# Gated attention in two passes: a second quarter split in hi and lo, the scaling of probabilities moved from POOL to ACT, and longer lags

## The chip, the core and the metric

The kernel runs on one core of a Trainium2 chip. The time is device microseconds of one execution, and it is compared as the median over runs. PE is the matmul engine, PEld its weight loads, DVE the vector engine, ACT the activation engine, POOL the GpSimd engine, SP the engine whose queue issues the DMAs.

## The reference

x is 16 images of 64 x 64 tokens with 512 channels, f32. With C = 512 and K = 128:

```python
g = groupnorm(x, 32 groups)            # over tokens and channels of a group
q = g @ Wq.T + bq
attn = softmax(q @ Mk.T, over the 4096 tokens of an image)
attn = attn / (1e-9 + attn.sum(over the 128 columns))
out = attn @ Mv.T + bv
out = (out - mean) * rsqrt(var + 1e-5) * gamma + beta   # per channel, all images
y = x + leaky(out + g, 0.2)            # leaky slope 0.2
```

## The kernel before

A tile is 512 tokens, 2048 floats per partition, one transfer of 1 MB; there are 128 tiles (NS), eight to an image (SB); an image is a "batch" b below. Wq, Mk and the group norm are folded: the logits of a tile are four products, one for each quarter of 128 channels, of the transposed x (`ring`) with weights `ATs` that ACT scales with the image's `rstd`.

The first pass computes attn for all tiles, spills it, and sums what the batch norm needs. It is software-pipelined by hand: step s works on tile s - LAG for each stage, and each engine has one program in which the stages of a step follow in a fixed order, with semaphores between engines. There are NS + LAG_GRAM + 1 steps. In a step:

- SP stores attn of tile s - 20 (LAG_NORM) and loads x of tile s + 3 into `stage`.
- PE makes 16 transposes of tile s (L468), then the logits of tile s - 10 (LAG_LOGITS): three quarters in plain f32 (L499, each matmul gives two records), then the last quarter (XSPLIT = 1) as three f32r products of hi and lo parts (L506: hi x hi, hi x lo, lo x hi). Then it turns the probabilities of tile s - 19 (L524) and adds tile s - 21 to a gram product (L531).
- ACT does the exp of tile s - 11 (L685), copies the transposes of tile s to `ring` (L698, two halves), in step 8b+9 scales the weights (L707, and the hi part of the split quarter L709), computes the factors `fscale` once a batch (L718), makes attn_hi of tile s - 20 (L732) and x_hi of tile s - 9 (L739, LAG_XSPLIT).
- POOL computes the guess for rstd in step 8b+9 (L360), adds attn to `attn_acc` (L368), makes attn_lo (L374), in step 8b+9 A_lo (L379), scales the probabilities of tile s - 18 with `fscale` (L386, LAG_PROBS), and makes x_lo (L392). For the last eight tiles the scaling is ACT's (L724).
- DVE normalizes the turned probabilities (L881 to L893), in step 8b+9 waits for POOL's guess and computes rstd (L851 to L857), sums the batch's weights once (wsum, L906), takes statistics of the ring (L915, four) and the row maxima of the logits (L922).

Once an image there are small products on PE: gmean and gvar in step 8b+8, the shift in step 8b+10 (L483) ahead of that step's logits. The steps from 128 on have no transposes: the drain. When the logits have ended too, what is left of the pipeline is the tail, with the batch-norm constants behind it. The second pass (128 tiles again) reads x and attn back and writes y; the change doesn't touch it.

In PE's program the split part of the logits is:

```python
pe.wait_ge(x_lo_ready, n + 1)
for c in range(XSPLIT):
    for w, v in ((0, 0), (0, 1), (1, 0)):
        mm = pe.matmul(bank, A_hl[:, par, w, c, :], x_hl[:, n % 3, v, c, :], start=False, ...)
```

Of the kernel before, what the change touches and what calls it, by code (L numbers as in the profile page):

```python
# [8 lines left out]
ALU = mybir.AluOpType  # L9
ACT = mybir.ActivationFunctionType  # L10
# [6 lines left out]
GROUPS = 32  # L17


LAG_XSPLIT = 9  # L20
LAG_LOGITS = 10
LAG_EXP = 11
LAG_PROBS = 18
LAG_TURN = 19
LAG_NORM = 20
LAG_GRAM = 21
XSPLIT = 1
STAGE = 3
SOFT = 11
ATTN_SLOTS = 3  # L30
# [8 lines left out]
def gated_attention_kernel(nc, x, Wq, bq, Mk, Mv, bv, gamma, beta, out):  # L39
    B, H, W_, C = x.shape  # L40
# [4 lines left out]
    SB = TOK // ST  # L45
    NS = B * SB
# [10 lines left out]
    with ExitStack() as ctx:  # L57
# [42 lines left out]
        fscale = sb("fscale", [P, 2, SB])  # L100
# [16 lines left out]
        with ExitStack() as first:  # L117
# [3 lines left out]
            soft = sb1("soft", [P, SOFT, ST])  # L121
# [81 lines left out]
        fscale_ready = sem("fscale_ready")  # L203
        probs_ready = sem("probs_ready")
# [54 lines left out]
        def tile_at(s, lag):  # L259

            return s - lag if 0 <= s - lag < NS else None
# [6 lines left out]
        def logit_bank(n):  # L268

            late = n + LAG_LOGITS - NS - 2  # L270
            return ps[:, 0, :] if late >= 0 and late % 2 == 0 else ps[:, 4, :]
# [12 lines left out]
        def _(sp):  # L284
# [10 lines left out]
            for s in range(STEPS):  # L295
# [5 lines left out]
                if n < NS:  # L301
                    sp.wait_ge(xt_ready, 2 * (n - STAGE + 1))
                    sp.dma_start(stage[:, n % STAGE, :], x_st[n]).then_inc(x_loaded[n % STAGE], 16)
                n = tile_at(s, LAG_LOGITS)
                if n is not None and n >= NS - X_SLOTS:
# [31 lines left out]
        @block.gpsimd  # L337
        def _(pool):
            pool.memset(ident[:, :], 0.0).then_inc(ident_zeroed, 1)
            pool.memset(gavg[:, :], 1.0 / GC).then_inc(ident_zeroed, 1)  # L340
            pool.memset(ones[:, :], 1.0).then_inc(consts_ready, 1)
            pool.memset(half_neg[:, :], -0.5).then_inc(consts_ready, 1)
            pool.wait_ge(ident_zeroed, 2)
            pool.affine_select(out=ident[:, :], in_=ident[:, :], compare_op=ALU.not_equal, fill=1.0, base=0,
                               pattern=[[-1, P]], channel_multiplier=1).then_inc(consts_ready, 1)

            gv = gavg[:, :].rearrange("p (g c) -> p g c", c=GC)
            pool.affine_select(out=gv, in_=gv, compare_op=ALU.is_ge, fill=0.0, base=0,
                               pattern=[[-GC, P // GC], [0, GC]], channel_multiplier=1).then_inc(gavg_lower, 1)
            pool.wait_ge(gavg_lower, 1)  # L350
            pool.affine_select(out=gv, in_=gv, compare_op=ALU.is_ge, fill=0.0, base=GC - 1,
                               pattern=[[GC, P // GC], [0, GC]], channel_multiplier=-1).then_inc(consts_ready, 1)
            pool.memset(attn_acc[:, :], 0.0).then_inc(acc_zeroed, 1)
            pool.wait_ge(acc_zeroed, 1)

            for s in range(STEPS):
                b = batch_at(s, 2)
                if b is not None:
                    pool.wait_ge(var_e_ready, b + 1)
                    pool.tensor_tensor(guess[:, :], var_e[:, b, :], half_neg[:, :], ALU.pow).then_inc(guess_ready, 1)  # L360

                n = tile_at(s, LAG_NORM)
                if n is not None:
                    q = n % ATTN_SLOTS
                    pool.wait_ge(attn_ready, n + 1)
                    if n >= 1:
                        pool.wait_ge(attn_added, n)
                    pool.tensor_tensor(attn_acc[:, :], attn_acc[:, :], attn[:, q, :], ALU.add).then_inc(attn_added, 1)  # L368
                    if n < NS - SB or n % 2 == 0:
                        pool.wait_ge(attn_hi_ready, n + 1)  # L370
                        if n > NS - SB:
                            pool.wait_ge(attn_lo_ready, n)
                        hl = attn_hl[:, n % 2, :, :, :]
                        pool.tensor_tensor(hl[:, :, 1, :], attn[:, q, :].rearrange("p (t k) -> p t k", t=4),  # L374
                                           hl[:, :, 0, :], ALU.subtract).then_inc(attn_lo_ready, 1)

                if b is not None:
                    pool.wait_ge(weights_scaled, b + 1)
                    pool.tensor_tensor(A_hl[:, b % 2, 1, :, :], ATs[:, b % 2, CH - XSPLIT:CH, :], A_hl[:, b % 2, 0, :, :],  # L379
                                       ALU.subtract).then_inc(weights_lo, 1)  # L380

                n = tile_at(s, LAG_PROBS)
                if n is not None and n < NS - SB:
                    q = n % SOFT
                    pool.wait_ge(fscale_ready, n // SB + 1)
                    pool.tensor_scalar(soft[:, q, :], soft[:, q, :], fscale[:, n // SB % 2, n % SB:n % SB + 1], 1.0, ALU.mult,  # L386
                                       ALU.mult).then_inc(probs_ready, 1)

                n = tile_at(s, LAG_XSPLIT)
                if n is not None:  # L390
                    pool.wait_ge(x_hi_ready, n + 1)
                    pool.tensor_tensor(x_hl[:, n % 3, 1, :, :].rearrange("p c n -> p (c n)"),  # L392
                                       ring[:, n % X_SLOTS, (CH - XSPLIT) * ST:CH * ST],
                                       x_hl[:, n % 3, 0, :, :].rearrange("p c n -> p (c n)"), ALU.subtract)\
                        .then_inc(x_lo_ready, 1)

            pool.wait_ge(bn_sbuf, 5)
            pool.tensor_tensor(guess[:, :], var_b[:, :], half_neg[:, :], ALU.pow).then_inc(bn_guess, 1)

            def spread_rstd(b):  # L400

                if b >= 1:
                    pool.wait_ge(r_psum, b)
                for c in range(CM):
                    ins = pool.tensor_scalar(rdiag[:, c, :], ident[:, :], rstd[:, b, CM + c:CM + c + 1], 1.0, ALU.mult, ALU.mult)
                ins.then_inc(rdiag_ready, 1)

            pool.wait_ge(rstd_ready, B)
            spread_rstd(0)
            for i in range(NS):  # L410
                b = i // SB
                pool.wait_ge(x2_loaded[i % X_SLOTS], loads(x2_loaded, i))
                if i % SB == 0:
                    pool.wait_ge(r_bc_ready, b + 1)
                if i >= 2:
                    pool.wait_ge(tok_summed[1], i - 1)
                xt = ring[:, i % X_SLOTS, :].rearrange("p (t c) -> p t c", t=4)[:, :, CC:C]
                pool.tensor_tensor(xr[:, i % 2, :, :], xt, r_bc[:, b % 2, :].unsqueeze(1).to_broadcast([P, 4, CC]),  # L418
                                   ALU.mult).then_inc(xr_ready, 1)
                if i % SB == 0 and b + 1 < B:  # L420
                    spread_rstd(b + 1)

        @block.tensor
        def _(pe):
# [28 lines left out]
            for s in range(STEPS):  # L453
# [31 lines left out]

                n = tile_at(s, LAG_LOGITS)
                if n is not None:
# [26 lines left out]

                n = tile_at(s, LAG_TURN)
                if n is not None:
# [160 lines left out]
        def _(act):  # L677
            for s in range(STEPS):
                n = tile_at(s, LAG_EXP)
                if n is not None:  # L680
                    b, g, q = n // SB, n % SB, n % SOFT
# [20 lines left out]
                if b is not None:  # L702
# [5 lines left out]
                    for c in range(XSPLIT):  # L708
                        ins = act.activation(A_hl[:, b % 2, 0, c, :], AT[:, CH - XSPLIT + c, :], ACT.Identity,  # L709
                                             scale=rstd[:, b, CH - XSPLIT + c:CH - XSPLIT + c + 1])  # L710
                    ins.then_inc(weights_scaled, 1)

                n = tile_at(s, LAG_PROBS)
                if n is not None and n % SB == 0:
                    b = n // SB
                    act.wait_ge(einv_ready, b + 1)
                    act.wait_ge(wexp_ready, b + 1)
                    act.activation(fscale[:, b % 2, :], wexp[:, b % 2, :], ACT.Identity, scale=einv[:, b % 2:b % 2 + 1])\  # L718
                       .then_inc(fscale_ready, 1)
                if n is not None and n >= NS - SB:  # L720
                    q = n % SOFT
                    act.wait_ge(fscale_ready, B)
                    act.wait_ge(probs_ready, n)
                    act.activation(soft[:, q, :], soft[:, q, :], ACT.Identity, scale=fscale[:, (B - 1) % 2, n % SB:n % SB + 1])\  # L724
                       .then_inc(probs_ready, 1)

                n = tile_at(s, LAG_NORM)
# [6 lines left out]

                n = tile_at(s, LAG_XSPLIT)
                if n is not None:
# [34 lines left out]
            def leaky(i, h):  # L771
# [13 lines left out]
                           scale=0.0).then_inc(Trow_zeroed, 1)  # L785
# [23 lines left out]
        def _(dve):  # L809
# [52 lines left out]
            for s in range(STEPS):  # L862
# [2 lines left out]
                if s == 9:  # L865
                    setup2()

                n = tile_at(s, LAG_PROBS)
                if n is not None and n % SB == 0:
                    b = n // SB  # L870
                    dve.wait_ge(nmax_ready, SB * (b + 1))
# [4 lines left out]
                n = tile_at(s, LAG_NORM)  # L876
                if n is not None:
                    q = n % ATTN_SLOTS
# [20 lines left out]
                b = batch_at(s, 2)  # L899
                if b is not None:  # L900
                    group_rstd(b)
                n = tile_at(s, LAG_PROBS)
                if n is not None and n % SB == 0:
                    b = n // SB
                    dve.wait_ge(wexp_ready, b + 1)
# [11 lines left out]

                n = tile_at(s, LAG_LOGITS)
                if n is not None:
# [21 lines left out]
                n = tile_at(s, LAG_NORM)  # L941
# [151 lines left out]
```

## Time and profile before

| what | value |
|---|---|
| median of 3 runs | 1635.76 us (1634.16 to 1636.63) |
| profiled execution: its own time | 1635.28 us |
| its span | 1633.4 us |
| PE busy in the span | 1578.5 us, 97% |
| DVE busy | 1227.4 us, 75% |
| ACT busy | 940.3 us, 58% |
| POOL busy | 902.4 us, 55% |
| first pass, with drain and tail | to about 845 us |

The shares are means over stages: in the first 800 us POOL is busy over seven tenths of the time and in the second pass three to four tenths. What a change is worth is read in the stage that it touches: which engine has no idle time there, and which wait ends last. The timeline gives each instruction, or a run of equal ones, with its start, its length and the idle time of the engine ahead of it; differences of starts say what an instruction occupies, which is less than its length where the next one starts before it has ended.

### The profile page before, as it was taken

The page shows a single profiled execution, that of the slowest core. Times are in us where ns is not written, and L with a number is a line of the kernel's source. Part 1 is how long each engine was busy: PE and PEld are TensorE (multiplying, and loading weights), DVE is VectorE, ACT ScalarE, POOL GpSimd, SP SyncE. Part 2 cuts the span into 40 slices and gives each one's busy share as a digit, 9 for nine tenths or more (in the row PEclk, how much of TensorE's full clock was granted, in tenths as well). Part 3 has the DMA queues.
Part 4 walks back from the last instruction along what each step waited for, and adds up shares of the span by engine and source line. Part 5 has one row for each costly group of instructions (what it writes and reads, how often), then busy time and mean ns, then how long its engine had stood idle before and what let it go on. Part 6 is the DMA issues. An engine that isn't in the chain of part 4 may idle for free.

```text
span 1633.4 us, 27913 instructions
## 1 busy us (share of the span) xinstructions
PE 1578.5 (97%) x10008; PEld 1271.5 (78%) x10008; DVE 1227.4 (75%) x2321; ACT 940.3 (58%) x1580; POOL 902.4 (55%) x705
## 2 busy tenths in 40 slices
PE   6999999999999999999879999999999999999997
PEld 6677777777777777776558888888888888888886
DVE  6688888888888888886647767677777667776776
ACT  5666666666666666665425555555555555555554
POOL 0267777777777777778833344334433444344332
PEclk9999999999999999999859999999999999999999
DMA  9656666666665666565626999999999999999995
GB/s 350 208 212 218 224 210 211 224 214 217 215 225 205 218 222 219 208 218 204 228 84 211 391 384 390 392 390 396 391 390 391 390 392 390 395 390 390 391 388 208
DMA packets 94056, 473.42 MB, mean 290 GB/s; under 512 B 10320, under 2 KB 11360, under 8 KB 44768
## 3 DMA queue, kind: packets, MB, share of 16 engines
q1 hardware_dynamic: 93920, 471.65, 77.5%
q8 instruction: 81, 1.33, 0.3%
q14 instruction: 55, 0.45, 0.1%
HBM read 303.83 MB, written 167.77 MB: 289 GB/s over the span
## 4 chain that ended last, share of the span: by engine, by line
PE 93%; issue 2%; DVE 2%; POOL 1%; DMA 1%; ACT 1%; SPq 0%; POOLq 0%; DVEq 0%; ACTq 0%
PE ps L499 20%; PE ps L468 13%; PE ps L632 8%; PE ps L616 7%; PE ps L506 5%; PE ps L604 5%; PE ps L605 4%; PE ps L607 4%; PE ps L606 4%; PE ps L635 4%; PE ps L636 4%; PE ps L637 4%; PE ps L592 3%; PE ps L531 3%; PE ps L524 3%
## 5 line engine op out<-in xcount | busy, mean ns | idle before, releaser
L418 POOL TENSOR_TENSOR stage<-ring,r_bc 128x1024 f32<-128x1024 f32 x128 | 305.3, 2385 | 460.6 <-DVE ps L1035 454.7
L915 DVE BATCH_NORM_STATS2 bnst<-ring 128x6 f32<-128x512 f32 x512 | 316.1, 680 | 56.3 <-ACT ring L698 56.2
L499 PE MATMUL ps<-ring,ATs 128*128 128x512 f32 x768 | 354.0, 597 | 0.6 <-ACT soft L685 0.5
L1035 DVE TENSOR_TENSOR ps<-ps,stage 128x512 f32<-128x512 f32 x256 | 177.8, 694 | 224.9 <-PE ps L607 222.5
L774 ACT ACTIVATE ps<-ps 128x512 f32<-128x512 f32 x256 | 149.0, 582 | 310.3 <-DVE ps L1035 310.3
L1041 DVE TENSOR_TENSOR ring<-ps,ring 128x1024 f32<-128x1024 f32 x256 | 300.4, 1215 | 3.6 <-ACT ps L774 3.6
L698 ACT ACTIVATE ring<-ps 128x1024 f32<-128x1024 f32 x256 | 248.0, 1020 | 54.7 <-PE ps L468 54.4
L468 PE MATMUL ps<-ident,stage 128*128 128x128 f32 x2048 | 246.7, 274 | 10.5 <-DMA stage<-in_x_dram 9.3
L468 PEld LDWEIGHTS ps<-ident,stage 128*128 128x128 f32 x2048 | 228.5, 141 | 12.6 <-issue 5.8
L499 PEld LDWEIGHTS ps<-ring,ATs 128*128 128x128 f32 x768 | 136.0, 190 | 124.0 <-issue 122.4
L768 ACT ACTIVATE stage<-ps,Tcol,rstd 128x512 f32<-128x512 f32 x256 | 199.3, 778 | 47.0 <-PE ps L637 46.6
L368 POOL TENSOR_TENSOR attn_acc<-attn_acc,attn 128x512 f32<-128x512 f32 x128 | 163.2, 1275 | 100.8 <-DVE attn L893 100.8
L685 ACT ACTIVATE soft<-ps,nmax 128x512 f32<-128x512 f32 x128 | 88.0, 688 | 224.2 <-DVE nmax L922 224.2
L374 POOL TENSOR_TENSOR attn_hl<-attn,attn_hl 128x512 fp32r<-128x512 f32 x124 | 159.0, 1282 | 68.7 <-ACT attn_hl L732 68.4
L392 POOL TENSOR_TENSOR x_hl<-ring,x_hl 128x512 fp32r<-128x512 f32 x128 | 165.9, 1296 | 27.3 <-ACT x_hl L739 27.2
L632 PE MATMUL ps<-ident,ring 128*128 128x128 f32 x1024 | 157.2, 276 | 12.7 <-issue 0.3
L604 PE MATMUL ps<-Wt_hi,attnT_hi 128*128 128x256 f32 x512 | 158.5, 310 | 2.0 <-DVE ring L1041 2.0
L506 PE MATMUL ps<-x_hl,A_hl 128*128 128x512 f32 x384 | 158.8, 521 | 0.4 <-POOL x_hl L392 0.4
L616 PE MATMUL ps<-ident,stage 128*128 128x128 f32 x1024 | 153.6, 272 | 0.0
L605 PE MATMUL ps<-Wt_lo,attnT_hi 128*128 128x256 f32 x512 | 144.4, 282 | 0.0
L606 PE MATMUL ps<-Wt_hi,attnT_lo 128*128 128x256 f32 x512 | 143.5, 280 | 0.0
L607 PE MATMUL ps<-Trow,neg_ones 128*128 128x256 f32 x512 | 143.5, 280 | 0.0
(147 smaller groups left out, 2691.4 us busy)
## 6 DMA issues: line engine op xcount, KB each, us to landing
stage<-in_x_dram SPq DMA_DIRECT2D x128, 1024.0 KB, 5.1
ring<-in_x_dram SPq DMA_DIRECT2D x128, 1024.0 KB, 9.9
out_dram<-ring SPq DMA_DIRECT2D x128, 1024.0 KB, 7.4
attn_spill<-attn SPq DMA_DIRECT2D x128, 256.0 KB, 2.2
attn<-attn_spill SPq DMA_DIRECT2D x128, 256.0 KB, 10.0
ring<-in_L_conv_Wq_dram SPq DMA_DIRECT2D x1, 1024.0 KB, 8.4
ring<-in_L_conv_Mk_dram SPq DMA_DIRECT2D x1, 256.0 KB, 5.2
ring<-in_L_conv_Mv_dram SPq DMA_DIRECT2D x1, 256.0 KB, 4.2
```

The lines of the kernel that those rows point to most:

```text
L418: pool.tensor_tensor(xr[:, i % 2, :, :], xt, r_bc[:, b % 2, :].unsqueeze(1).to_broadcast([P, 4, CC]), ALU.mult).then_inc(xr_ready, 1)
L468: mm = pe.transpose(xtb[:, c, t * P:(t + 1) * P], xs[:, s % STAGE, t, c * P:(c + 1) * P], ident[:, :])
L499: pe.matmul(bank, ATs[:, par, c, :], ring[:, n % X_SLOTS, c * ST:(c + 1) * ST], start=(c == 0), stop=False, skip_group_check=True)
L506: mm = pe.matmul(bank, A_hl[:, par, w, c, :], x_hl[:, n % 3, v, c, :], start=False, stop=(c == XSPLIT - 1 and w == 1), skip_group_check=True)
L604: pe.matmul(bank, attnT_hi[:, i % 3, tok], Wt_hi[:, :], start=(t == 0), stop=False, skip_group_check=True)
L605: pe.matmul(bank, attnT_hi[:, i % 3, tok], Wt_lo[:, :], start=False, stop=False, skip_group_check=True)
L606: pe.matmul(bank, attnT_lo[:, i % 3, tok], Wt_hi[:, :], start=False, stop=False, skip_group_check=True)
L616: mm = pe.transpose(half_b[:, h, 0, t, c * P:(c + 1) * P], zs[:, i % 2, c, (2 * h + t) * P:(2 * h + t + 1) * P], ident[:, :])
L632: pe.matmul(q_b[:, c, t * P:(t + 1) * P], xt, ident[:, :], is_transpose=True, start=(t == 0), stop=False, skip_group_check=True)
L698: act.activation(ring[:, s % X_SLOTS, 2 * h * ST:2 * (h + 1) * ST].rearrange("p (c n) -> p c n", c=2), xtb[:, 2 * h:2 * h + 2, :], ACT.Cop ...
L915: ins = dve.bn_stats(bnst[:, s // SB % 2, c, s % SB, :], ring[:, s % X_SLOTS, c * ST:(c + 1) * ST])
L1041: dve.tensor_tensor(xh, half_b[:, h, :, :, :].rearrange("p f t c -> p t f c"), xh, ALU.add).then_inc(y_ready[h], 1)
```

## The change

XSPLIT goes from 1 to 2: two quarters of the logits' products are split in hi and lo and two stay plain f32. x_hl and A_hl get twice the columns, ACT's x_hi and POOL's x_lo work on 1024 columns instead of 512, A_lo on 256 instead of 128, and ACT makes two hi parts of the weights in step 8b+9. The scaling of the probabilities leaves POOL; ACT does it for all tiles, between the weights and attn_hi. The lags of split, logits and exp grow by one step; the factors, which had the lag of the scaling, get a lag of their own that grows by one (LAG_SCALE = 19), and scaling, turn, norm and gram grow by two.

```diff
-LAG_XSPLIT = 9
-LAG_LOGITS = 10
-LAG_EXP = 11
-LAG_PROBS = 18
-LAG_TURN = 19
-LAG_NORM = 20
-LAG_GRAM = 21
-XSPLIT = 1
+LAG_XSPLIT = 10
+LAG_LOGITS = 11
+LAG_EXP = 12
+LAG_SCALE = 19
+LAG_PROBS = 20
+LAG_TURN = 21
+LAG_NORM = 22
+LAG_GRAM = 23
+XSPLIT = 2
...
-                n = tile_at(s, LAG_PROBS)
-                if n is not None and n < NS - SB:
-                    q = n % SOFT
-                    pool.wait_ge(fscale_ready, n // SB + 1)
-                    pool.tensor_scalar(soft[:, q, :], soft[:, q, :], fscale[:, n // SB % 2, n % SB:n % SB + 1], 1.0, ALU.mult,
-                                       ALU.mult).then_inc(probs_ready, 1)
-
...
-                n = tile_at(s, LAG_PROBS)
+                n = tile_at(s, LAG_SCALE)
                 if n is not None and n % SB == 0:
                     b = n // SB
                     act.wait_ge(einv_ready, b + 1)
                     act.wait_ge(wexp_ready, b + 1)
                     act.activation(fscale[:, b % 2, :], wexp[:, b % 2, :], ACT.Identity, scale=einv[:, b % 2:b % 2 + 1])\
                        .then_inc(fscale_ready, 1)
-                if n is not None and n >= NS - SB:
+                n = tile_at(s, LAG_PROBS)
+                if n is not None:
                     q = n % SOFT
-                    act.wait_ge(fscale_ready, B)
-                    act.wait_ge(probs_ready, n)
-                    act.activation(soft[:, q, :], soft[:, q, :], ACT.Identity, scale=fscale[:, (B - 1) % 2, n % SB:n % SB + 1])\
+                    act.wait_ge(fscale_ready, n // SB + 1)
+                    act.activation(soft[:, q, :], soft[:, q, :], ACT.Identity, scale=fscale[:, n // SB % 2, n % SB:n % SB + 1])\
                        .then_inc(probs_ready, 1)
```

On DVE the two stages that prepare the factors (L873 and L906) take LAG_SCALE for LAG_PROBS.

## Rows read from the trace of the kernel before

**Rows 1.** Busy time by stretch: us, PE, PEld, DVE, ACT, POOL, clock, DMA, GB/s

```profile
300.00:400.00 100.00, 100.00 (x577) 74.26 (x576) 85.15 (x204) 65.25 (x113) 75.97 (x70) 1.00 0.62 216
```

**Rows 2.** Timeline of PE, one regular step: start, length, instruction, count

```profile
404.20 1.91 PE L468 MATMUL ps<-ident,stage 128*128 128x128 f32 x16
405.95 2.74 PE L499 MATMUL ps<-ring,ATs 128*128 128x512 f32 x6
...
409.22 0.60 PE L524 MATMUL ps<-ident,soft 128*128 128x128 f32 x4
...
410.13 1.91 PE L468 MATMUL ps<-ident,stage 128*128 128x128 f32 x16
```

**Rows 3.** Timeline of POOL behind the last transposes, in brackets idle time before

```profile
753.88 1.28 POOL L368 TENSOR_TENSOR attn_acc<-attn_acc,attn 128x512 f32<-128x512 f32 x1 [1.77 <-DVE attn L893]
...
795.12 1.30 POOL L392 TENSOR_TENSOR x_hl<-ring,x_hl 128x512 fp32r<-128x512 f32 x1
...
802.13 1.27 POOL L374 TENSOR_TENSOR attn_hl<-attn,attn_hl 128x512 fp32r<-128x512 f32 x1 [0.61 <-ACT attn_hl L732]
```

**Rows 4.** Timeline of PE's weight loads in that step

```profile
408.10 0.19 PEld L506 LDWEIGHTS ps<-x_hl,A_hl 128*128 128x128 f32 x1 [0.24 <-issue]
```

**Rows 5.** Groups by line: count, busy us, mean ns, idle before

```profile
L418 POOL TENSOR_TENSOR stage<-ring,r_bc 128x1024 f32<-128x1024 f32 x128 | 305.3, 2385 | 460.6 <-DVE ps L1035 454.7 <-ACT r_bc L751 5.8
L698 ACT ACTIVATE ring<-ps 128x1024 f32<-128x1024 f32 x256 | 248.0, 1020 | 54.7 <-PE ps L468 54.4
L392 POOL TENSOR_TENSOR x_hl<-ring,x_hl 128x512 fp32r<-128x512 f32 x128 | 165.9, 1296 | 27.3 <-ACT x_hl L739 27.2
...
L379 POOL TENSOR_TENSOR A_hl<-ATs,A_hl 128x128 fp32r<-128x128 f32 x16 | 7.4, 462 | 5.4 <-ACT A_hl L709 5.4
...
L724 ACT ACTIVATE soft<-soft,fscale 128x512 f32<-128x512 f32 x8 | 5.7, 708 | 0.0
```

**Rows 6.** Timeline of ACT, a regular step and step 73 (8b+9)

```profile
405.33 1.94 ACT L698 ACTIVATE ring<-ps 128x1024 f32<-128x1024 f32 x2 [0.34 <-PE ps L468]
...
419.41 1.27 ACT L707 ACTIVATE ATs<-AT,rstd 128x128 f32<-128x128 f32 x4
420.58 0.39 ACT L709 ACTIVATE A_hl<-AT,rstd 128x128 fp32r<-128x128 f32 x1
```

**Rows 7.** Timeline of POOL, step 73

```profile
417.25 1.02 POOL L360 TENSOR_TENSOR guess<-var_e,half_neg 128x4 f32<-128x4 f32 x1
...
421.57 1.28 POOL L374 TENSOR_TENSOR attn_hl<-attn,attn_hl 128x512 fp32r<-128x512 f32 x1 [2.06 <-ACT attn_hl L732]
422.81 0.46 POOL L379 TENSOR_TENSOR A_hl<-ATs,A_hl 128x128 fp32r<-128x128 f32 x1
...
423.90 1.29 POOL L392 TENSOR_TENSOR x_hl<-ring,x_hl 128x512 fp32r<-128x512 f32 x1
```

**Rows 8.** Timeline of DVE, step 73, the rstd that waited for the guess

```profile
418.70 0.16 DVE L857 SCALAR_TENSOR_TENSOR rstd<-ps,guess 128x4 f32<-128x4 f32 x1
```

**Rows 9.** Timeline of PE, step 74 (8b+10)

```profile
422.39 1.91 PE L468 MATMUL ps<-ident,stage 128*128 128x128 f32 x16
...
424.95 1.96 PE L499 MATMUL ps<-ring,ATs 128*128 128x512 f32 x4
```

**Rows 10.** Timeline of PE, end of step 127 and the last logits

```profile
750.26 0.60 PE L524 MATMUL ps<-ident,soft 128*128 128x128 f32 x4
...
796.48 0.95 PE L506 MATMUL ps<-x_hl,A_hl 128*128 128x512 f32 x3
797.27 0.60 PE L524 MATMUL ps<-ident,soft 128*128 128x128 f32 x4
```

**Rows 11.** Timeline of ACT in the fill, step 9

```profile
41.50 1.28 ACT L707 ACTIVATE ATs<-AT,rstd 128x128 f32<-128x128 f32 x4 [0.98 <-DVE rstd L857]
```

**Rows 12.** Timeline of PE in the fill, the start of step 12

```profile
51.84 1.36 PE L468 MATMUL ps<-ident,stage 128*128 128x128 f32 x11
```

**Rows 13.** Timeline of DVE, step 74, the sum over the batch's weights

```profile
424.29 0.92 DVE L906 SCALAR_TENSOR_TENSOR wsum<-wexp,esum 128x8 f32<-128x8 f32 x1
```

More of the change, by code:

```diff
@@ L866, in _ @@
                     setup2()
-                n = tile_at(s, LAG_PROBS)
+                n = tile_at(s, LAG_SCALE)
                 if n is not None and n % SB == 0:
@@ L901, in _ @@
                     group_rstd(b)
-                n = tile_at(s, LAG_PROBS)
+                n = tile_at(s, LAG_SCALE)
                 if n is not None and n % SB == 0:
```

## The prediction, made before the changed kernel was run

> **What bounds the kernel now.** I read first the busy time by stretch: in the first pass PE is busy for all of 100 us, DVE for 85, POOL for 76, ACT for 65 [rows 1]. Then PE's instructions in order: 16 transposes, six records of three plain f32 matmuls (L499), three split ones (L506), four transposes of probabilities (L524), the gram product, and the next step's transposes without a gap, 410.13 - 404.20 = 5.93 us a step [rows 2]. So in the steps with transposes 0.1 us taken from PE is worth 0.1 us a step, as long as the other engines deliver in time. Behind the last transposes POOL is the one without idle time, as in the steps that end with x_lo at 795.12 [rows 3], and sets the pace. These are two stages with two limits, and the change helps one and burdens the other.
>
> **What PE saves in a step.** The f32 records start at 405.95 and, for the sixth, at 408.10 (the weight load for the matmul after it stands there) [rows 2, 4]: (408.10 - 405.95)/5 = 0.43 each, 0.858 for the two of a quarter. The six end at 408.52; the three split matmuls fill the time to L524 at 409.22: 0.70, or 0.232 each [rows 2]. One more split quarter costs 3 x 0.232 and removes 0.858: 0.162 us a tile. The transposes (1.75) and turn and gram (0.91 from L524 to the next L468) stay. A regular step becomes 5.77.
>
> **What POOL and ACT get.** x_lo goes from 512 to 1024 columns. Such an instruction isn't in the first pass; a line through 462 ns at 128 columns and 1296 at 512 gives 2.17 ns a column and 2.41 us. Bounds: 2.385 (another product of 1024 columns) and 2 x 1.296 = 2.59 [rows 5]. I take 2.41, nearest to the row of equal width; the next instruction starts 0.05 before its end, so it occupies 2.36. A_lo goes to 256 columns: 0.46 to 0.92, by the same line 0.74 (0.69 occupied). POOL loses the scaling (0.65 occupied). ACT gets that scaling, 0.708 long and 0.62 to the next start, and an x_hi of 1024 columns, about the 1.02 of the ring copy of that width [rows 5], 0.95 occupied (0.43 more); six weight instructions a batch instead of five, (420.58 - 419.41)/4 = 0.29 each [rows 6]. None of this costs anything in a regular step: ACT holds 0.65 x 5.93 + 0.62 + 0.43 = 4.9 us of 5.77, POOL 1.24 + 1.24 + 2.36 = 4.84, DVE is unchanged. Replayed from the transposes' start: ring copies end at 3.0 (405.33 and 1.94 long [rows 6]), scaling 3.6, attn_hi 4.2, attn_lo on POOL 4.3 to 5.5, x_lo 5.5 to 7.9, which is 2.1 in the next step; PE wants it after transposes and four f32 records, at 1.75 + 1.72 = 3.47. The cover is 1.3 us. ACT is free at 5.1, ahead of the row maxima that the exp needs, and PE wants the exp only behind the next transposes. The lags move no wait onto SP's queue: loads still wait for the transposes and spills for attn. A copy into the ring waits for logits of the step before, which PE has issued ahead of the transposes that it copies.
>
> **Where the cover is gone: once a batch.** In step 8b+9 POOL must first compute the guess, DVE's rstd waits for that, and ACT scales the weights from rstd. Before, guess ran 417.25 to 418.27, rstd ended at 418.86, the weights stood on ACT from 419.41, then attn_hi; on POOL attn_lo 421.57, A_lo, scaling, x_lo 423.90 to 425.19 [rows 6 to 8]. PE wanted that x_lo at 424.95 + 2.57 = 427.52 [rows 9], 2.3 us later. After the change, with t from the transposes of step 8b+8, which now lasts 6.16: attn_lo 4.28, x_lo 5.52 to 7.93, guess to 8.90, rstd (0.6 as before) to 9.50, weights 9.54 (six, to 11.29), scaling on ACT to 11.91, attn_hi done 12.54, attn_lo 12.62 to 13.86, A_lo to 14.55, x_lo to 16.96. Step 8b+10 starts at 6.16 + 5.78 = 11.94, so this is 5.02 into it. PE reaches it after transposes, shift (together 424.95 - 422.39 = 2.56) and four f32 records (1.72), at 4.28 [rows 9]. It waits 0.74, plus 0.05 to start and 0.1 because the first weight load wasn't made ahead (0.79 for three split matmuls that had waited, 796.48 to 797.27 [rows 10], against 0.70): 0.89. Exp of that step ends 2.2 into the next, under its 2.56, and POOL has caught up one step later, 2.4 against 3.47. Batches 2 to 14 (steps 25 to 121) do this: 13 x 0.89 = 11.6 us. With the bounds of x_lo (counted twice in the chain) and of A_lo it is 0.55 to 1.45 each, 7 to 19 us.
>
> **Fill.** The logits start a step later. In step 10 only transposes and the shift stand on PE; then the six weights from 41.50 [rows 11] end at 43.25, the copies of tile 10 at 45.1, x_hi at 46.1, x_lo at 48.6, and PE ends the first split logits (1.49 after a wait) at 50.2, where it started step 12 at 51.84 [rows 12]: -1.6. Both then have the steps 12 to 127 ahead, 116 logits each: -116 x 0.162 = -18.8. Two turns and grams move behind step 127: -2 x 0.91 = -1.8. With the stalls step 127 ends 1.6 + 18.8 + 1.8 - 11.6 = 10.6 us earlier.
>
> **Drain.** Before, step 127 ended at 750.26 + 0.91 = 751.17 and the last x_lo at 795.12 + 1.30 = 796.42 [rows 3, 10]: 45.3 later. After: attn_acc starts 2.71 behind that end as before (753.88 [rows 3]), attn_lo and x_lo follow to 7.6, guess 8.6, rstd 9.2, weights 10.95, scaling 11.6, attn_hi 12.2, attn_lo 13.5, A_lo 14.2, x_lo of tile 119 at 16.6. Eight more tiles (one more than before, as the split lags one step more) at 1.24 + 1.24 + 2.36 = 4.84, and 0.2 where the factors of the batch delay attn_hi: 55.6. That is +10.3.
>
> **Tail.** Behind the last x_lo come three more split matmuls (0.7), and one tile more is left to normalize. Before, attn_lo of tile 118 started 802.13 - 796.42 = 5.7 behind it [rows 3]; now tile 117 goes first, its attn_hi behind exp, factors and one scaling ends at 6.3, its attn_lo runs to 7.65, attn_acc of 118 to 8.9. From there all is the same: +3.2. The second pass isn't touched.
>
> **The sum**: -1.6 - 18.8 - 1.8 + 11.6 + 10.3 + 3.2 = +2.9 on the profiled run's own 1635.28 (span 1633.40 and 1.88 around it; 0.5 under the median of 1635.76): 1638.2, I say 1638. The unknown costs alone give 1633 to 1648.
>
> **A lock between POOL and DVE.** wsum on DVE, eight columns from two SBUF operands, took 0.92 us in this batch, from 424.29 to 425.21, and POOL's x_lo of that time ended at 425.19 [rows 7, 13]. The Trainium skill (SBUF — State Buffer, "SBUF: two separate sides") says that GpSimd and a DVE instruction with two SBUF inputs share a port pair by an exclusive lock held for the whole instruction; by that rule x_lo twice as long holds wsum longer, which speaks against the change, and the trace agrees in this one place. In my replay wsum is ready 1.9 into step 8b+11 and x_lo ends at 2.4, so it is held 0.5, no more than now, and the sum stays. If attn_acc, queued behind x_lo, goes first as well, factors and row maxima come 1.1 later and the exp ends 1.9 into the next step instead of ahead of 1.75: 0.15 x 14, 1640.
>
> **The rivals.** Slower: POOL's x_lo costs twice the old one, 2.59; two in the chain and a dearer A_lo make each stall 1.45, nine in the drain 1.6 more: 1647. It decides from about 2.45 on; the line through two widths and the row of 1024 columns speak against, that this row has other operands and no neighbour on DVE speaks for it. With the hold of wsum 0.35. Faster: the batch's chain is shorter than I replay it, because attn_hi comes as early as before, and PE's stall goes: 1638 - 11.6 = 1626.6. For it speaks that the engines overlap the ends of their instructions, which a replay counts coarsely; against, that each link stands in the rows. 0.22. That the change doesn't do what it says, split matmuls being no cheaper in a row of six than f32: 1638 + 18.8 = 1657; the rows show only rows of three, 0.03. My own case, no change that can be told, takes 0.38, and 0.02 go to a drain that is shorter than replayed.
>
> **How the numbers follow.** About 0.2% (3.3 us) is what a measurement of this kernel can tell from no change: 1632.5 to 1639.0. Faster 0.22 + 0.02 = 0.24, same 0.38, slower 0.35 + 0.03 = 0.38. The likeliest case's own range is 1633 to 1639, and 1638 lies near its upper end. For 8 in 10 I reach from 1627.5 (into the faster rival) to 1647.5 (the slower one).
>
> **What would show it.** Right: regular steps of 5.77 us on PE; a wait of PE L506 for POOL's x_lo, once a batch, 0.9 us in 13 steps 8b+10; POOL repeating every 4.8 us behind the last transposes; x_lo at 2.4 us; the last x_lo at about 796 again. Wrong: waits for exp or for the scaling in regular steps (ACT too full), no wait in steps 8b+10, a step other than 5.77, or a drain whose steps cost what they did.

## The result, and the profile after

The changed kernel takes 1641.8 us (median of 6 runs, 1641.0 to 1642.55) against 1634.25 for the kernel before (6 runs, 1634.03 to 1636.63): ratio 1.0042, 95% interval 1.0032 to 1.0053. It is slower, by 0.42%. The forecast, 1638 and no change that can be told, lies 3.8 us under that; its range held the time, its likeliest case did not come. The profiled execution took 1642.55, its span is 1640.7.

In line numbers after the change the transposes are L462, the plain f32 matmuls L493, the split ones L500, turn and gram L518 and L525, x_lo L386, guess L361, attn_lo L375, the scaling L718, attn_hi L726, wsum L900.

Busy time by stretch after, the same 100 us as in [rows 1], then the drain:

```profile
300.00:400.00 100.00, 98.88 (x585) 76.79 (x584) 86.39 (x204) 83.19 (x132) 83.52 (x55) 1.00 0.64 220
...
760.00:800.00 40.00, 34.93 (x143) 22.60 (x144) 18.51 (x54) 23.55 (x42) 39.44 (x25) 0.96 0.70 237
```

PE is no longer busy all the time in the first pass, ACT went from 65 to 83, POOL from 76 to 84, and in the drain POOL is busy for 39.4 of 40 us. Who waited for whom on PE after (total us, times, longest):

```profile
PE ps L500 <- POOL x_hl L386: 14.2, 21, 3.5
...
PE ps L518 <- ACT soft L718: 2.2, 1, 2.2
```

Before there was one such wait, of 0.4 us. Now the wait for x_lo comes 21 times. This is PE in steps 65 and 66 (8b+9 and 8b+10) after, which answers to [rows 2, 9]:

```profile
363.47 1.91 PE L462 MATMUL ps<-ident,stage 128*128 128x128 f32 x16
365.22 1.88 PE L493 MATMUL ps<-ring,ATs 128*128 128x512 f32 x4
366.53 1.96 PE L500 MATMUL ps<-x_hl,A_hl 128*128 128x512 f32 x6
...
369.25 1.91 PE L462 MATMUL ps<-ident,stage 128*128 128x128 f32 x16
371.00 0.95 PE L477 MATMUL ps<-shift,AT 128*128 128x1 f32 x8
371.81 1.96 PE L493 MATMUL ps<-ring,ATs 128*128 128x512 f32 x4
374.35 1.66 PE L500 MATMUL ps<-x_hl,A_hl 128*128 128x512 f32 x6 [0.57 <-POOL x_hl L386]
375.84 0.60 PE L518 MATMUL ps<-ident,soft 128*128 128x128 f32 x4
...
376.75 0.49 PE L462 MATMUL ps<-ident,stage 128*128 128x128 f32 x3
```

Step 65 lasts 369.25 - 363.47 = 5.78, step 66 376.75 - 369.25 = 7.50 where 6.67 would do without the wait (step 8b+10 has that length in e2 and f1 below, which lack it): 0.83. POOL and ACT of the same batch, which answer to [rows 6, 7]:

```profile
362.85 2.41 POOL L386 TENSOR_TENSOR x_hl<-ring,x_hl 128x1024 fp32r<-128x1024 f32 x1
365.21 1.02 POOL L361 TENSOR_TENSOR guess<-var_e,half_neg 128x4 f32<-128x4 f32 x1
366.20 1.28 POOL L369 TENSOR_TENSOR attn_acc<-attn_acc,attn 128x512 f32<-128x512 f32 x1
369.96 1.28 POOL L375 TENSOR_TENSOR attn_hl<-attn,attn_hl 128x512 fp32r<-128x512 f32 x1 [2.47 <-ACT attn_hl L726]
371.20 0.73 POOL L380 TENSOR_TENSOR A_hl<-ATs,A_hl 128x256 fp32r<-128x256 f32 x1
371.89 2.40 POOL L386 TENSOR_TENSOR x_hl<-ring,x_hl 128x1024 fp32r<-128x1024 f32 x1
```

```profile
366.88 1.28 ACT L701 ACTIVATE ATs<-AT,rstd 128x128 f32<-128x128 f32 x4 [0.34 <-DVE rstd L851]
368.06 0.68 ACT L703 ACTIVATE A_hl<-AT,rstd 128x128 fp32r<-128x128 f32 x2
368.65 0.71 ACT L718 ACTIVATE soft<-soft,fscale 128x512 f32<-128x512 f32 x1
369.27 0.61 ACT L726 ACTIVATE attn_hl<-attn 128x512 fp32r<-128x512 f32 x1
```

The chain is there link by link. POOL stands idle for 2.47 us in its middle, waiting for attn_hi, and then needs x_lo finished at 374.29 for a PE that reached it at 373.5.

Where the 7.3 us of the two profiled executions lie, cut at the start of the transposes of steps 10 and 12, at the end of step 127, at the end of the last x_lo and at the first matmul behind the constants (PE L563 before, L557 after):

| stretch | before | after | difference | forecast |
|---|---|---|---|---|
| to step 10 | 40.32 | 41.92 | +1.6 | 0 |
| steps 10 and 11 (fill) | 11.52 | 10.63 | -0.9 | -1.6 |
| steps 12 to 127 | 699.33 | 692.85 | -6.5 | -9.0 |
| drain, to the last x_lo | 45.25 | 55.82 | +10.6 | +10.3 |
| tail and constants | 48.30 | 51.33 | +3.0 | +3.2 |
| second pass | 788.68 | 788.15 | -0.5 | 0 |

The ends of these stretches in the trace after, PE and then POOL:

```profile
41.92 1.97 PE L462 MATMUL ps<-ident,stage 128*128 128x128 f32 x16 [0.92 <-DVE bias L818]
...
46.01 3.40 PE L462 MATMUL ps<-ident,stage 128*128 128x128 f32 x16 [1.33 <-ACT ring L692]
...
52.55 0.71 PE L462 MATMUL ps<-ident,stage 128*128 128x128 f32 x5
...
744.49 0.60 PE L518 MATMUL ps<-ident,soft 128*128 128x128 f32 x4
...
852.55 0.69 PE L557 MATMUL ps<-ident,MvT 128*128 128x128 f32 x2 [3.92 <-DVE MvT L990]
```

```profile
794.00 2.40 POOL L386 TENSOR_TENSOR x_hl<-ring,x_hl 128x1024 fp32r<-128x1024 f32 x1
796.32 1.32 POOL L369 TENSOR_TENSOR attn_acc<-attn_acc,attn 128x512 f32<-128x512 f32 x1
797.58 1.31 POOL L375 TENSOR_TENSOR attn_hl<-attn,attn_hl 128x512 fp32r<-128x512 f32 x1
798.82 2.40 POOL L386 TENSOR_TENSOR x_hl<-ring,x_hl 128x1024 fp32r<-128x1024 f32 x1
```

A drain step is 798.82 - 794.00 = 4.82 long on POOL, without a gap. The first row of the table isn't the change's: step 3 starts at 18.0 to 18.1 us in four of the ten profiled executions of this study (before, e2, e4 and f4) and at 19.4 to 20.0 in the other six, with kernels that do the same up to there. It goes with TensorE's granted clock: from 10 to 20 us its mean is 0.83 in each of those six executions, as PE was at its 1.2 GHz level for a part of that time, and 1.00 in each of the four.

What the forecast lacks is in the steps 12 to 127. In the changed kernel twelve of the steps 8b+12 last 6.01 where the others last 5.77, 0.24 more. DVE in step 67 (8b+11), which answers to [rows 13], and POOL beside it:

```profile
378.65 1.75 DVE L900 SCALAR_TENSOR_TENSOR wsum<-wexp,esum 128x8 f32<-128x8 f32 x1
...
380.52 2.45 DVE L909 BATCH_NORM_STATS2 bnst<-ring 128x6 f32<-128x512 f32 x4
382.89 0.68 DVE L916 TENSOR_REDUCE nmax<-ps 128x1 f32<-128x512 f32 x1
```

```profile
376.72 2.43 POOL L386 TENSOR_TENSOR x_hl<-ring,x_hl 128x1024 fp32r<-128x1024 f32 x1
379.07 1.30 POOL L369 TENSOR_TENSOR attn_acc<-attn_acc,attn 128x512 f32<-128x512 f32 x1
```

wsum starts while x_lo runs and ends at 380.40, with attn_acc (380.37), not with x_lo (379.15). The statistics, the row maxima and with them the exp come late, and PE needs that exp before it can write the next logits. ACT's exp in step 68, and PE in that step:

```profile
383.60 0.69 ACT L679 ACTIVATE soft<-ps,nmax 128x512 f32<-128x512 f32 x1 [0.57 <-DVE nmax L916]
```

```profile
382.52 1.91 PE L462 MATMUL ps<-ident,stage 128*128 128x128 f32 x16
384.43 1.98 PE L493 MATMUL ps<-ring,ATs 128*128 128x512 f32 x4
385.85 1.95 PE L500 MATMUL ps<-x_hl,A_hl 128*128 128x512 f32 x6
```

The exp ends at 384.29, and PE starts the logits 1.91 into the step instead of 1.75 (365.22 - 363.47 in step 65); the split matmuls follow 1.42 later instead of 1.31.

### The profile page after: what moved, and what is told of

Its sections match the earlier page's. It is cut to its first block, busy times and chain, and to the rows that moved or that the text cites. A ratio compares the mean times of both kernels' runs of the same rounds, so it can differ in the third digit from the quotient of the medians.

```text
span 1640.7 us, 28178 instructions
## 1 busy us (share of the span) xinstructions
PE 1569.7 (96%) x10136; PEld 1299.2 (79%) x10136; DVE 1233.7 (75%) x2321; ACT 1070.7 (65%) x1716; POOL 965.7 (59%) x585
## 4 chain that ended last, share of the span: by engine, by line
PE 78%; POOL 9%; ACT 5%; issue 5%; DVE 2%; DMA 1%; SPq 0%; ACTq 0%; POOLq 0%; DVEq 0%
PE ps L462 10%; PE ps L493 8%; PE ps L500 8%; PE ps L626 8%; PE ps L610 7%; PE ps L598 5%; PE ps L599 4%; PE ps L601 4%; PE ps L600 4%; PE ps L629 4%; POOL x_hl L386 4%; PE ps L631 4%; PE ps L630 4%; PE ps L586 3%; PE ps L525 2%
## 5 line engine op out<-in xcount | busy, mean ns | idle before, releaser
L386 POOL TENSOR_TENSOR x_hl<-ring,x_hl 128x1024 fp32r<-128x1024 f32 x128 | 307.0, 2398 | 27.0 <-ACT x_hl L733 27.0
L462 PE MATMUL ps<-ident,stage 128*128 128x128 f32 x2048 | 249.0, 276 | 12.2 <-DMA stage<-in_x_dram 9.7
L500 PE MATMUL ps<-x_hl,A_hl 128*128 128x512 f32 x768 | 244.3, 453 | 14.2 <-POOL x_hl L386 14.2
L493 PE MATMUL ps<-ring,ATs 128*128 128x512 f32 x512 | 246.0, 603 | 0.5 <-ACT soft L679 0.5
L462 PEld LDWEIGHTS ps<-ident,stage 128*128 128x128 f32 x2048 | 230.8, 142 | 14.4 <-issue 7.6
L500 PEld LDWEIGHTS ps<-x_hl,A_hl 128*128 128x128 f32 x768 | 143.0, 188 | 105.6 <-issue 47.7
L375 POOL TENSOR_TENSOR attn_hl<-attn,attn_hl 128x512 fp32r<-128x512 f32 x124 | 159.7, 1288 | 98.6 <-ACT attn_hl L726 98.6
```

The costliest lines, as they stand in the source:

```text
L462: mm = pe.transpose(xtb[:, c, t * P:(t + 1) * P], xs[:, s % STAGE, t, c * P:(c + 1) * P], ident[:, :])
L493: pe.matmul(bank, ATs[:, par, c, :], ring[:, n % X_SLOTS, c * ST:(c + 1) * ST], start=(c == 0), stop=False, skip_group_check=True)
```

## The experiments

Each kernel ran interleaved with the kernel before on the same chip; its ratio is to those runs (median 1635.77 in the first four, 1636.43 in the last four).

**e1: wexp in PSUM.** Is it the hold of wsum that lengthens the steps 8b+12?

```diff
-        wexp = sb("wexp", [P, 2, SB])
+        wexp = misc[:, 64:64 + 2 * SB].rearrange("p (b g) -> p b g", b=2)
```

> wexp lives in PSUM instead of SBUF, so wsum on DVE has only one SBUF operand; nothing else changes. My theory, that wsum is held by POOL's running instructions and that this makes the exp of step 8b+12 late: wsum falls from a mean of 1.35 us to under 0.3, the steps 8b+12 lose their 0.25 us and are 5.77, in 14 batches 3.4 us: about 1638.4. Rival, that those 0.25 us come from ACT being full in step 8b+11 (exp, wexp, copies, factors, scaling, both hi parts): wsum may become short, but the steps stay 6.0 and the time at 1641.8.

Measured: 1637.71 us, ratio 1.0010 (1.0001 to 1.0020). The line of wsum in the groups of before, and of e1:

```profile
L906 DVE SCALAR_TENSOR_TENSOR wsum<-wexp,esum 128x8 f32<-128x8 f32 x16 | 12.4, 776 | 0.8 <-ACT wexp L690 0.8
```

```profile
L900 DVE SCALAR_TENSOR_TENSOR wsum<-ps,esum 128x8 f32<-128x8 f32 x16 | 2.5, 156 | 0.7 <-ACT ps L684 0.7
```

All sixteen take 0.16 us, the steps 8b+12 are 5.76, and eight steps take 48.17 instead of 48.51. The steps 8b+10 are 7.43, close to the 7.49 of the changed kernel. So the hold is real, hangs on the second SBUF operand, and cost 0.24 us in each of twelve batches; the rival, ACT too full in step 8b+11, falls.

**e2: attn_hi first on ACT.** Is it the chain over the weights that makes PE wait in the steps 8b+10?

```diff
+                n = tile_at(s, LAG_NORM)
+                if n is not None:
+                    act.wait_ge(attn_ready, n + 1)
+                    if n >= 2:
+                        act.wait_ge(gram_done, n - 1)
+                    act.activation(attn_hl[:, n % 2, :, 0, :], attn[:, n % ATTN_SLOTS, :].rearrange("p (t k) -> p t k", t=4),
+                                   ACT.Copy).then_inc(attn_hi_ready, 1)
                 b = batch_at(s, 2)
                 if b is not None:
                     act.wait_ge(rstd_ready, b + 1)
...
-                n = tile_at(s, LAG_NORM)
-                if n is not None:
-                    act.wait_ge(attn_ready, n + 1)
...
                 n = tile_at(s, LAG_XSPLIT)
```

> On ACT the hi part of attn is made ahead of the batch's weights and of the scaling instead of behind them; nothing else changes. My theory, that PE's wait in steps 8b+10 is the chain guess, rstd, weights, scaling, attn_hi, attn_lo, A_lo, x_lo: attn_lo no longer waits for the weights, x_lo of step 8b+9 ends about 1.5 us earlier, the steps 8b+10 fall from 7.5 to 6.66, 13 x 0.83 = 10.8, and in the drain step 129 and the tail gain 1 to 1.5 us each: about 1629. Rival, that POOL has simply too much to do in steps 8b+8 to 8b+10 (guess, A_lo and two long x_lo), so that the order on ACT doesn't matter: the steps stay near 7.5 and the time at 1640 to 1642.

Measured: 1624.64 us, ratio 0.9928 (0.9916 to 0.9941), faster than the kernel before. POOL in one of the steps 8b+9 of e2:

```profile
357.80 1.02 POOL L361 TENSOR_TENSOR guess<-var_e,half_neg 128x4 f32<-128x4 f32 x1
358.79 1.28 POOL L369 TENSOR_TENSOR attn_acc<-attn_acc,attn 128x512 f32<-128x512 f32 x1
360.03 1.31 POOL L375 TENSOR_TENSOR attn_hl<-attn,attn_hl 128x512 fp32r<-128x512 f32 x1
361.78 0.74 POOL L380 TENSOR_TENSOR A_hl<-ATs,A_hl 128x256 fp32r<-128x256 f32 x1 [0.44 <-ACT A_hl L711]
363.34 2.38 POOL L386 TENSOR_TENSOR x_hl<-ring,x_hl 128x1024 fp32r<-128x1024 f32 x1 [0.82 <-ACT x_hl L733]
```

attn_lo follows attn_acc at once, x_lo ends 7.9 us behind the guess's start instead of 9.1, and the steps 8b+10 are 6.67. The work on POOL is the same, so the rival, too much work, falls: it was the order on ACT. It gained more than expected because wsum is not held any more either (177 ns on average): POOL is ahead by then and has an idle moment. Drain and tail are 2.2 and 3.2 shorter in the profiled execution, but 2.6 of the tail's 3.2 are not the change's: from the end of the gram product to the first matmul behind the constants it took 12.1 us, in the other nine profiled executions of this study 14.7 each. The mean granted clock there was 0.64 in e2 (820 to 832 us) and 0.50 in f1 (815 to 829.7 us). That the rest is again the scaling, which no longer stands ahead of attn_hi, is argued and not shown.

**e3: one split quarter** (XSPLIT back to 1, all else as changed).

> The changed kernel with one split quarter as before (XSPLIT 1), so that only the longer lags and the move of the scaling to ACT remain. My theory: regular steps are 5.93 again, x_lo takes 1.3, PE never waits for x_lo in steps 8b+10, wsum is held 1.3 at most, and in the drain POOL has 3.7 us a step, so PE sets the pace at about 4.25. Fill -2.7, two turns and grams -1.8, drain +2.6, tail +2.5: about 1635, no more than 1 us from the kernel before. Rival, that the lags or the scaling on ACT cost by themselves: 1638 to 1642.

Measured: 1636.21 us, ratio 0.9998 (0.9989 to 1.0006). Regular steps 5.93, steps 8b+10 6.82 as before the change, wsum 157 ns, no wait for x_lo. Lags and the move of the scaling cost nothing that can be told; the loss comes with the second split quarter.

**e4: the scaling back on POOL** for all but the last eight tiles.

> The changed kernel with the scaling back on POOL for all but the last eight tiles; two split quarters and the longer lags stay. My theory: POOL has 5.5 us of work in steps of 5.77, x_lo of step 8b+9 is as late as now (0.62 less on ACT, 0.65 more on POOL), wsum is held longer because POOL runs on, and the drain goes at 5.5 us a step instead of 4.84 for nine steps: +6 in the drain and 2 to 8 from the batches, 1650 to 1656. Rival, that moving the scaling gave nothing: 1642.

Measured: 1663.11 us, ratio 1.0162 (1.0148 to 1.0176), slower than expected. The drain was as expected (POOL 5.48 a step, 61.7 in all), but wsum is held 2.4 us and the steps 8b+12 take 6.70, the steps 8b+10 7.88, which is 0.69 and 0.39 more than in the changed kernel, 9 and 5 us over 13 batches where I had 2 to 8 for both. The list of waits of PE in e4:

```profile
PE ps L507 <- POOL x_hl L393: 23.7, 21, 3.9
...
PE ps L500 <- ACT soft L686: 9.2, 14, 0.7
```

The second line is the exp that came late behind wsum, 13 of the 14 times in a step 8b+12. So the move of the scaling to ACT is what makes a second split quarter bearable.

**f1: attn_hi first, and one split quarter for the last nine tiles.** Is it x_lo that sets the drain's pace?

```diff
+ONE_SPLIT = 9
...
+        def plain(n):
+            return XSPLIT - 1 if n >= NS - ONE_SPLIT else 0
...
-                    for c in range(CH - XSPLIT):
+                    for c in range(CH - XSPLIT + plain(n)):
...
-                    for c in range(XSPLIT):
+                    for c in range(plain(n), XSPLIT):
```

and x_hi and x_lo of these tiles have 512 columns.

> The kernel with attn_hi first on ACT, and the last nine tiles split one quarter alone (the other three plain f32), so that POOL's x_lo has 512 columns again where there are no transposes left. My theory, that POOL's x_lo of 1024 columns sets the drain's pace: POOL has 3.75 us a step there instead of 4.85, PE at some 4.2 sets the pace, the last x_lo ends about 46 to 48 behind step 127 instead of 53.6, and the time is about 7 us under that of attn_hi first, 1618. Rival, that the drain hangs on the chain logits, maxima, exp, or on the number of its steps: the steps stay near 4.8 and the time at 1623 to 1625.

Measured: 1620.02 us, ratio 0.9903 (0.9889 to 0.9916). POOL in the drain of f1:

```profile
764.80 1.29 POOL L392 TENSOR_TENSOR x_hl<-ring,x_hl 128x512 fp32r<-128x512 f32 x1
766.49 1.28 POOL L374 TENSOR_TENSOR attn_acc<-attn_acc,attn 128x512 f32<-128x512 f32 x1 [0.40 <-DVE attn L894]
767.72 1.29 POOL L380 TENSOR_TENSOR attn_hl<-attn,attn_hl 128x512 fp32r<-128x512 f32 x1
768.96 1.29 POOL L392 TENSOR_TENSOR x_hl<-ring,x_hl 128x512 fp32r<-128x512 f32 x1
```

A step is 768.96 - 764.80 = 4.16, with POOL waiting, and the last x_lo ends 46.0 behind step 127. The rival (pace set by the chain over the exp) falls. The drain is 7.6 us shorter than e2's. Between the last x_lo and the constants the profiled execution is 2.9 longer (51.1 against 48.2), but 2.6 of that is the 12.1 us that e2's execution alone had, not a cost of f1. By the ratios f1 gains 0.25% on e2, about 4 of the expected 7 us; the two ran on different chips, and their intervals touch.

**f2: the changed kernel with the old lags of split, logits, exp and factors.**

> The changed kernel with the old lags of split, logits, exp and factors (9, 10, 11, 18; the scaling 19, then 20, 21, 22). Theory, that the longer lag of the logits only costs a step in the drain (4.85) and gives back about 3 in the fill, because x_lo and not the weights is late in steps 8b+10: steps 8b+10 stay near 7.5, one drain step fewer, about 1640. Rival, that the lag keeps PE from waiting for weights and A_lo in steps 8b+10: these steps are 8 us or longer, 13 x 0.5 or more, 1647 and up.

Measured: 1639.04 us, ratio 1.0014 (1.0005 to 1.0023). Steps 8b+10 take 7.53 as with the longer lags, so the longer lag was not what kept weights and A_lo in time, and the rival falls. The spans differ by 3.1 us, the ratios by 0.28%, more than the 2 us expected: wsum is held 2.4 us here, but in step 8b+10, where PE waits for x_lo anyway, and the steps 8b+12 are 5.78.

**f3: attn_hi first with the old lags.**

> attn_hi first on ACT together with the old lags. Theory: no waits in steps 8b+10 (6.67), a shorter drain, wsum now falls in step 8b+10 and may be held by POOL's x_lo there, under 0.3 us a batch: 1621 to 1624. Rival, that weights or A_lo come too late for logits in the step after: steps 8b+10 above 7 us, 1630 and up.

Measured: 1626.18 us, ratio 0.9937 (0.9924 to 0.9951): 2 us over the expectation and not to be told from e2. The steps 8b+10 are 6.67, so the rival falls, but against the shorter drain (49.1, not 53.6) stand steps 10 and 11 (13.0 us, not 9.9, with the logits of one tile more in them) and the steps 12 to 127 (1.0 longer: one turn and one gram product more). The tail's 50.9 against 48.2 is for the most part e2's 12.1 us again.

**f4: attn_hi first, old lags and the short drain together.**

> attn_hi first, the old lags, and one split quarter for the last nine tiles: if the three terms are what I hold them to be they add up, 1615 to 1618. Rival, that the gains of lags and drain are the same microseconds: 1618 to 1620, no better than attn_hi first with the short drain.

Measured: 1619.21 us, ratio 0.9896 (0.9882 to 0.9910): not to be told from f1. The number is the rival's, but its reason is not shown: with attn_hi first the old lags gained nothing that can be told without the short drain either (f3). Against f1 the drain is 4.0 us shorter (42.0, not 46.0), steps 10 and 11 are 2.3 longer and the steps 12 to 127 1.0: what the old lags take out of the drain they largely put ahead of it. f1 and f4 are the fastest versions of this study, 1.0% under the kernel before.

## Why the prediction was right or wrong

- **A regular step of 5.77**: right, 5.75 to 5.78. The split matmuls cost 0.232 in a row of six too; the rival that they would not be cheaper falls.
- **x_lo at 2.41, A_lo at 0.74**: right, 2.398 on average and 0.72 to 0.75. The slower rival with x_lo at 2.59 did not come.
- **The stall in the steps 8b+10, 0.89 in 13 batches**: right in mechanism, 0.83 in size; x_lo of step 65 ended 5.04 into step 66, forecast 5.02. e2 took the chain apart at the link that the prediction named, and the stall went. The faster rival supposed that attn_hi would come early by itself; it did not, but e2 shows what that is worth.
- **"In my replay ... it is held 0.5, no more than now, and the sum stays"**: this step failed. Its two times were right: wsum was ready 1.90 into step 67 and x_lo ended at 2.40. The prediction let wsum run when x_lo ends; the trace shows attn_acc, queued behind x_lo, going first, so wsum is held 1.75. The case was priced as an aside, at 0.15 for each of 14 batches; it came in 12 and cost 0.24 in each, 2.9 us. In one batch (step 35) wsum did end with x_lo, after 0.50, and step 36 took 5.78: there the sum's own case came. The exclusive lock that the Trainium skill describes (SBUF — State Buffer, "SBUF: two separate sides") is what e1 bears out, in as far as a hold that ends with a POOL instruction and goes with the second SBUF operand does: 1.75 us with two, 0.16 with one. What the prediction got wrong was who goes first when x_lo ends, and its 2.9 us are the largest part of the way from "no change" to "slower". It had rows on its side: in the kernel before, wsum was held in 13 batches and ended with x_lo in all of them (0.91 to 0.93).
- **The fill, -1.6**: -0.9 in this execution. The granted clock after was 0.72 on average from 44 to 50 us, and the 16 transposes of step 11 took 3.40 at 46.01 against 1.91 at full rate: PE fell from its 2.4 GHz level to 1.2. In e2 the same stretch ran at clock 1.00 and took 9.87, which is -1.65. e1 and f1, with the same work there, took 10.65 and 10.66 with the clock at 0.76 and 0.78, so three of these four executions lost it. PE had idled 1.33 us ahead of these transposes in all four, so what else decides is open.
- **Drain +10.3 and tail +3.2**: right, +10.6 and +3.0.
- **The sum**: +2.9 forecast, +7.3 in the profiled executions. Of the gap of 4.4, 2.9 is wsum, 1.6 the start and 0.7 the fill, both with PE at the lower clock for a while; stalls a little shorter (13 x 0.06 = 0.8) and the second pass (0.5) go the other way, and 0.5 is spread over what is left.

## What to carry to other kernels

When work moves onto an engine that is only three quarters full, replay the step in which that engine has its rare extra work, not the regular one: here the regular steps gained 0.16 us each and one step in eight gave five of these eight gains back, until one instruction was moved ahead of the weights. An engine that is hidden beside PE in the steady state may set the pace in the drain, where PE has less to do; the last tiles can be given another split of the work. And where two instructions wait for the same one to end, price both orders and take the dearer one for the sum, even where the rows of the kernel before show the cheaper one: here they did, and the changed kernel took the other.

## What was not expected of the hardware

A DVE instruction of eight columns took 1.7 us in 12 of 16 batches, and 2.4 in 13 of e4's, held through parts of two POOL instructions on end; with one operand in PSUM it took 0.16 us in all of them, beside the same POOL work. The order isn't fixed: in 13 batches each of the kernel before, f2, f3 and f4 it ended with the running x_lo (after 0.9, 2.4, 1.2 and 1.2 us), though attn_acc followed x_lo there without a gap too. What decides is open. And the same start of the program takes 1.3 to 2.0 us longer where the granted clock falls for a while before the fourth tile, which it did in six of ten executions; 1.6 is a fifth of what this change is measured at.
